# Attention megakernel: the sums over graph labels read contiguous runs, ScalarE fills them, and some weight work and table loads change tiles

**Trace summary.** How to read it: one execution, slowest core, us unless ns; L and a number is a source line. 1 busy time by engine, 2 the same in 40 slices (tenths; PEclk the granted TensorE clock), 3 DMA queues, 4 the chain that set the end, 5 groups by cost and what they waited for, 6 DMA issues and landing times. The chain is left out here.

```text
span 2917.8 us, 68187 instructions
## 1 busy us (share of the span) xinstructions
PE 2843.4 (97%) x27746; PEld 2435.0 (83%) x27746; DVE 2216.7 (76%) x2955; ACT 1602.1 (55%) x3253; POOL 1050.4 (36%) x675
## 2 busy tenths in 40 slices
PE   8898999999999999999999999999999999989998
PEld 6788889999887777777777777777788999989998
DVE  4699986555536888888888888888577766687876
ACT  2566653332214777777777777777233565554442
POOL 1222110000001444444444444446556555573332
PEclk9999999999999999999999999999999999999999
DMA  7222236553695433333333333332564555587775
GB/s 240 79 99 67 95 128 225 213 217 102 217 317 152 117 88 88 89 88 90 94 89 92 92 89 88 89 96 88 188 245 141 206 203 198 218 291 227 242 241 173
DMA packets 277104, 445.06 MB, mean 153 GB/s; under 512 B 37848, under 2 KB 152696, under 8 KB 273224
## 3 DMA queue, kind: packets, MB, share of 16 engines
q1 hardware_dynamic: 267940, 434.48, 45.8%
q0 software_dynamic: 576, 6.29, 0.5%
q10 hardware_dynamic: 8292, 0.05, 0.2%
HBM read 266.99 MB, written 173.74 MB: 151 GB/s over the span
## 5 line engine op out<-in xcount | busy, mean ns | idle before, releaser
L1889 DVE TENSOR_REDUCE head_nm<-b_ps 128x1 f32<-128x1024 f32 x510 | 599.2, 1216 | 16.3 <-PE b_ps L1832 3.3
L1800 ACT ACTIVATE b_p<-b_ps,head_nm 128x1024 f32<-128x1024 f32 x510 | 562.2, 1112 | 0.0
L1861 PE MATMUL b_po<-b_pt,b_v 128*64 128x256 f32 x4096 | 498.4, 385 | 0.8 <-DVE b_pt L1909 0.8
L1805 ACT ACTIVATE b_pt<-b_tp_act 128x512 f32<-128x512 f32 x512 | 307.8, 601 | 307.9 <-PE b_tp_dve L1844 307.9
L1909 DVE COPY b_pt<-b_tp_dve 128x512 f32<-128x512 f32 x512 | 350.9, 686 | 116.6 <-PE b_tp_dve L1844 116.6
L1844 PEld LDWEIGHTS b_tp_act<-ident,b_p 64*128 64x128 f32 x4096 | 311.3, 138 | 125.0 <-issue 100.4
L1861 PEld LDWEIGHTS b_po<-b_pt,b_v 128*64 128x64 f32 x4096 | 271.9, 136 | 128.6 <-ACT b_pt L1805 0.9
L1844 PE MATMUL b_tp_act<-ident,b_p 64*128 64x64 f32 x4096 | 347.3, 225 | 2.4 <-issue 2.4
L1844 PE MATMUL b_tp_dve<-ident,b_p 64*128 64x64 f32 x4096 | 347.8, 225 | 0.0
L1844 PEld LDWEIGHTS b_tp_dve<-ident,b_p 64*128 64x128 f32 x4096 | 311.5, 138 | 9.1
L2389 POOL TENSOR_TENSOR d_blocks<-d_blocks 128x512 f32<-128x512 f32 x124 | 181.8, 1466 | 112.2 <-ACT d_blocks L2441 105.6
(11 more groups left out here) (444 smaller groups left out, 7605.7 us busy)
## 6 DMA issues: line engine op xcount, KB each, us to landing
b_raw_q<-q_t SPq DMA_DIRECT2D x124, 256.0 KB, 4.3
x_mlp_raw<-hidden_blocks SPq DMA_DIRECT2D x112, 256.0 KB, 3.7
d_x_second_raw<-hidden_blocks SPq DMA_DIRECT2D x112, 256.0 KB, 3.4
hidden_blocks<-d_blocks SPq DMA_DIRECT2D x32, 768.0 KB, 3.5
k_t<-p_out SPq DMA_DIRECT2D x64, 256.0 KB, 2.2
q_t<-p_out SPq DMA_DIRECT2D x64, 256.0 KB, 2.3
v_n<-p_out SPq DMA_DIRECT2D x64, 256.0 KB, 3.5
b_v<-v_n SPq DMA_DIRECT2D x32, 512.0 KB, 3.9
```

Of the source, the lines that this page charges most:

```text
L1800: act.activation(pr[k % 4][:], ps[k % 2][:], ACT.Exp, bias=nm[:, k % 4:k % 4 + 1], accum_out=rs[:, n:n + 1]).then_inc(exp_done, 1)
L1805: act.activation(dst, src, ACT.Copy).then_inc(t_out[0], 1)
L1861: mm = pe.matmul(po[rows, (blk % 2) * 2 * P:(blk % 2 + 1) * 2 * P], vt[u][:, kc, rows], pt[blk % 2][h][:, kc, :], start=(kc == 0), stop=(k ...
L1889: dve.tensor_reduce(nm[:, k % 4:k % 4 + 1], ps[k % 2][:], axis=AX.X, op=ALU.max, negate=True).then_inc(max_done, 1)
```

**Timings so far.**

- median of 3 runs: 2922.01 us (2920.53 to 2923.34)
- profiled execution: 2919.6 us, span 2917.8 us
- busy over the span: TensorE 97%, VectorE 76%, ScalarE 55%, GpSimd 36%
- busy from 104 to 410 us (the graph stage): TensorE 283.08, VectorE 270.77, ScalarE 193.42, GpSimd 58.33 us

**Task.**

```python
for d in range(2):
    A = adj_f if d == 0 else jnp.swapaxes(adj_f, 1, 2)
    A = A[:, :, :NONGT, :]                  # [B, N, 20, 11]
    cond = A.sum(-1)
    vb = A @ w_bias + b_bias
    output = output + _gat_attention(self_feat, cond, vb, Wq[d], bq[d], Wk[d], bk[d], Wout[d], bout[d])
...
    mask = cond_adj[:, :, None, :] > 0
    aff = jnp.where(mask, aff, NEG) + label_bias[:, :, None, :]
    w = jax.nn.softmax(aff, axis=-1)
```

**Patch.**

`prod` becomes [neighbour, label], a new tile `labels` holds the labels as floats in the same order, and ScalarE writes both ahead of one signal; VectorE's two sums follow that signal and read runs of 11. The mask's small operation moves behind both sums. The weight work has other tiles, and the tables of the next graph are loaded two tiles later (`tables` issues 28 small DMAs from the sync queue, in the same order as the loads of x and labels; the weights `load_w` are issued at k = 5, before and after).

```diff
-    W_HIGH = {7: (0, 0), 9: (0, 1), 11: (0, 2), 13: (0, 3), 15: (1, 0), 18: (1, 1), 20: (1, 2), 23: (1, 3)}
-    W_SUM = {7: (0, 0), 8: (0, 2), 14: (1, 0), 15: (1, 2)}
-    W_REST = {9: (0, 0), 10: (0, 1), 12: (0, 2), 16: (0, 3), 17: (1, 0), 19: (1, 1), 21: (1, 2), 24: (1, 3)}
+    W_HIGH = {7: (0, 0), 11: (0, 1), 13: (0, 2), 15: (0, 3), 18: (1, 0), 20: (1, 1), 22: (1, 2), 23: (1, 3)}
+    W_SUM = {7: (0, 0), 9: (0, 2), 14: (1, 0), 15: (1, 2)}
+    W_REST = {11: (0, 0), 13: (0, 1), 17: (0, 2), 18: (0, 3), 20: (1, 0), 22: (1, 1), 23: (1, 2), 24: (1, 3)}
     SPLIT = {k: divmod(n + KC, KC) for n, k in enumerate((1, 2, 3, 4, 8, 10, 12, 14, 16, 17, 19, 21))}
...
-    TAB_AT = 5
+    TAB_AT = 7
...
+        labels = sb("labels", [P, HJ, L0])
...
             def weighted(k):
                 act.wait_ge(adj_in[k % 2], 16 * (k // 2 + 1))
                 act.wait_ge(prod_read, k)
+                act.copy(labels[:], adj[k % 2][:].rearrange("p l j -> p j l"))
                 for l in range(L0):
-                    i = act.activation(prod[:, l, :], adj[k % 2][:, l, :], ACT.Copy, scale=wrow[:, l:l + 1])
+                    i = act.activation(prod[:, :, l], adj[k % 2][:, l, :], ACT.Copy, scale=wrow[:, l:l + 1])
                 i.then_inc(prod_done, 1)
...
             def bias(k):
 
                 s = sm[k % 2]
-                dve.wait_ge(adj_in[k % 2], 16 * (k // 2 + 1))
-                link(dve.reduce_sum(s[:, 1, :], adj[k % 2][:].rearrange("p l j -> p j l"), axis=AX.X))
-                dve.tensor_scalar(s[:, 2, :], s[:, 1, :], 0.0, NEG, ALU.is_le, ALU.mult)
                 dve.wait_ge(prod_done, k + 1)
-                link(dve.reduce_sum(s[:, 0, :], prod[:].rearrange("p l j -> p j l"), axis=AX.X))
+                dve.reduce_sum(s[:, 1, :], labels[:], axis=AX.X)
+                link(dve.reduce_sum(s[:, 0, :], prod[:], axis=AX.X))
+                link(dve.tensor_scalar(s[:, 2, :], s[:, 1, :], 0.0, NEG, ALU.is_le, ALU.mult))
                 dve.sem_inc(prod_read, 1)
                 i = dve.scalar_tensor_tensor(out=s[:, 3, :], in0=s[:, 0, :], scalar=wrow[:, L0:L0 + 1], in1=s[:, 2, :],
                                              op0=ALU.add, op1=ALU.add)
```

More of the change, by code:

```diff
@@ L166, in first_tile @@
         at("bd0", [P, NC0, HC * D0]), [at("x5%d" % n, [P, (KC + 1) * P]) for n in range(2)], at("xh0", [P, (KC + 1) * P], F32R),
-        at("xl0", [P, KC * P], F32R), [at("adj%d" % n, [P, L0, HJ], I32) for n in range(2)], at("prod", [P, L0, HJ]),
+        at("xl0", [P, KC * P], F32R), [at("adj%d" % n, [P, L0, HJ], I32) for n in range(2)], at("prod", [P, HJ, L0]),
         [at("sm%d" % n, [P, 4, HJ]) for n in range(2)], at("rs", [P, 2]), at("x_copy", [P, F]), at("wrow", [P, L0 + 1]),
@@ L366, in _ @@
                     for m in range(L0):
-                        i = act.activation(first.prod[:, m, :], first.adj[0][:, m, :], ACT.Copy, scale=first.wrow[:, m:m + 1])
+                        i = act.activation(first.prod[:, :, m], first.adj[0][:, m, :], ACT.Copy, scale=first.wrow[:, m:m + 1])
                     i.then_inc(first.prod_done, 1)
@@ L601, in _ @@
             dve.wait_ge(first.prod_done, 1)
-            dve.reduce_sum(z[:, 0, :], first.prod[:].rearrange("p l j -> p j l"), axis=AX.X).then_inc(first.step, 1)
+            dve.reduce_sum(z[:, 0, :], first.prod[:], axis=AX.X).then_inc(first.step, 1)
             dve.wait_ge(first.step, 3)
```

**Predicted.** The prediction took a VectorE-ScalarE loop in the graph stage as the bound, TensorE close behind. Loop +28 us, less 18 us (weight work 8, row wait 10), gave +10 us: 2932 us, range 2919 to 2946.

**After the run.** New time over old: 1.0115, so slower.

The kernel takes 2956.61 us after the change (median of 4, 2954.95 to 2958.47) against 2922.2 us before: a ratio of 1.0115, 95% interval 1.0102 to 1.0128. It is 34 us slower. The direction was forecast, the size was not: 2932 us was predicted, and 2956.6 lies above the range.

A forecast was written before the change was run, and what follows sets the result against it.

The forecast's parts named there:

- The loop sets the period, and its gain or loss reaches the end: Graph stage: a loop through VectorE and ScalarE sets the period, TensorE close behind; later stages are TensorE's.
- VectorE would wait for the products and for the copy before both sums: Graph stage: the label sum, which filled VectorE's 0.93 us gap before the products' end, now waits with the products' sum.
- The copy costs 0.65 us in the loop: ScalarE's new label copy: 0.5 us by the exponential's 0.74 for 640 elements, say 0.65 with strides.
- The mask, the sums and the rest behind the products take 2.3 us: VectorE behind the products: two contiguous sums of about 0.6 us each, the separately linked mask and the tail, 2.3 us.
- Away from the splits, the weight work gives back 8 us: VectorE's weight subtractions, 2375 ns where 1.4 us is expected, and weight sums give back about 8 us away from GpSimd's splits.
- The wait of 8.8 us for rows queued behind tables and weights goes, for 10 us: The 8.77 us wait for rows goes with tables two tiles later; with its after-effects, -10 us.
- 28 forecast: Graph-stage loop: 3.9 us instead of 3.0, 0.9 longer over 31 tiles, +28 us.
- the contention: VectorE's weight work meeting GpSimd's splits: moving it away was to give back about 8 us.

**Why the direction was right and the size wrong.**

**The main cause.** The change lengthens a loop through two engines by about 1.32 us in each of 30 tiles of the graph stage: VectorE's add, maximum and subtraction, ScalarE's exponential, row sum, copy of the labels and products, VectorE's sums, and the next add. A plain tile went from 8.63 to 9.95 us. The largest part is the new copy on ScalarE, ahead of the products, for whose end VectorE stands still: 0.97 us a tile, 29 us in all. The rest lies behind the products: the label sum and the mask's operation now follow them, and the mask's waits for GpSimd's add, 0.35 us a tile; and the last operation of the bias, so delayed, now runs into GpSimd's splits, 5 us more than they cost before. Moving the same copy ahead of the exponential, where ScalarE was waiting anyway, took the kernel from 2956.6 to 2929.4 us. Without the copy, with VectorE summing the labels and making the mask itself while the products are made, the rest of the change ran in 2910.7 us, 12 us faster than the kernel before. So it is neither the strided writing of the products nor the moved weight work or tables that made it slow.

**Where VectorE's saving went.** Each sum fell from 1.0 us to 0.6. The label sum had cost nothing before, since it ran while the products were made (VectorE was ready 0.93 us before they were). The products' sum was followed by small operations that wait for GpSimd's add to the output, which starts when the products are done and takes 1.3 us. In the run without the copy, where that sum was 0.4 us shorter and the loop otherwise as before, the operation behind it took 0.95 us instead of 0.57: it ended with the add, as before.

**Step by step.**

- *The loop sets the period, and its gain or loss reaches the end.* Right. From the first add to the last the stage grew by 34.8 us, the kernel by 34.4.
- *VectorE would wait for the products and for the copy before both sums.* Right: 56.1 us of new waiting in 30 tiles, where 1.4 us had been.
- *The copy costs 0.65 us in the loop.* Too small. It took 1.03 us by itself and delayed the products by 0.92 us from start to start. It had been priced by a contiguous activation, of 0.74 us for 640 elements, with 0.15 added for strides. The eleven product instructions, which now write with a step of 44 bytes, went from 2.50 to 2.55 us together. Over 30 tiles the products' delay of 0.97 instead of 0.65 is 10 us.
- *The mask, the sums and the rest behind the products take 2.3 us.* Too small: 2.48 us in a plain tile. The two sums were sized rightly, at 0.6 us each; that leaves 1.1 us for the mask's operation and what follows it, with no wait for GpSimd among them. The mask's operation waits for GpSimd's add and takes 0.65 us; with the add cut to 8 columns it took 0.18 us and the kernel 2941.6 us.
- *Away from the splits, the weight work gives back 8 us.* This step failed. The weight subtractions did fall from 2375 to 1226 ns, but the splits now held up another operation of VectorE, in all 12 tiles: the last one of the bias, 1.61 us instead of 0.26. In the kernel before, eight splits met weight work, which took about 1.4 us longer each time; the other four met mostly the add that reads the logits from PSUM, and cost 0.4 us or less where that can be read. The account went from about 11 us to 16.3 us, so the term was +5 instead of -8. With the splits cut to 8 columns the changed kernel took 2942.1 us. With the weight work back in its old tiles the subtractions still took 1225 ns: the moves gained nothing there, as the split is over when VectorE, itself held up, comes to the weights. What brought the small operation under the split is the order behind the products, not the time of the copy: with the copy ahead of the exponential it still took 1.62 us beside a split. Without the copy, and with the label sum and the mask ahead of the products' end again, it was over before the split began, and the splits cost 4 us in all where they had cost 11. So most of the forecast gain was there to be had, but not with the label sum and the mask behind the products; which of the two does it was not separated.
- *The wait of 8.8 us for rows queued behind tables and weights goes, for 10 us.* Right: 10.2 us in the trace, of which a new wait of 0.8 us, two tiles later, takes back a little. With the weight work and the tables in their old tiles a wait of 6.1 us came back, and the kernel took 2965.6 us.

The loop was undersized by 12 us (28 forecast, 40 measured), the contention by 13 us. Together they are, within a microsecond, the difference between the 10 us forecast and the 34 us measured. Both misses were on the slow side, so the direction did not hang on them.

**What holds VectorE's operations beside GpSimd.** In these runs an operation of VectorE with two SBUF inputs, or a `tensor_scalar` from SBUF to SBUF, that begins during one of GpSimd's adds or splits isn't done before that ends. A small one ends with it: 113.19 + 1.61 against 113.18 + 1.57. A weight subtraction that began with a split at 204.10 did most of its work after it and took 2.62 us instead of 1.23. A reduction beside the same add keeps its 0.60 us. The Trainium skill (SBUF — State Buffer, "Who interferes with whom") has this as an exclusive lock of a shared port pair, "Issue order, not op shape, decides who blocks", with reductions never contending. The traces agree as far as they go: in every such case here GpSimd began first and VectorE waited; no run shows the other order. By that rule the shortened reductions could not have been slowed, but what follows them could.

A sum over labels 160 bytes apart took 1.00 us for 440 elements, and 0.60 us side by side. The Trainium skill (Advanced Engine Details and Errata, "SBUF Cachelines") says that accesses which each hit another line of 16 bytes pay a penalty; the trace agrees for VectorE.

**What stays open.** Whether the copy's 1.03 us comes from its read step of 160 bytes or from the conversion of integers wasn't tried: no run copies contiguous integers. The clock granted to TensorE was 0.95 instead of 0.98 from 104 to 407 us, but VectorE's wait for logits was no larger in that stretch, so it is not part of the loss.

**What to carry to other kernels.**

Work that is moved off a busy engine has to be followed along the loop between the engines, not counted as busy time. Here the sum had been free in the shadow of the other engine's work, and its replacement stood in front of that work; the same copy, issued where its engine waits, left the products' end where it had been (3.80 us behind the exponential's start, 3.76 before the change). An operation that is moved behind another one moves into new neighbours too: the label sum and the mask, put behind the products, brought the small operation after them under GpSimd's splits. Before an operation is shortened, look at what the one after it will meet, and when contending work is moved away from an engine's long operation, look at which small one takes its place.

**What had not been expected of the hardware.**

- A 40-element operation of VectorE that takes 0.18 us alone took 0.65 us beside the end of a GpSimd add and 1.55 us beside a whole split. Small operations pay the full remainder of GpSimd's instruction, so their place matters as much as that of large ones.
- ScalarE took 1.03 us to copy 440 integers with a step of 160 bytes to contiguous floats, where its pass over 512 contiguous floats took 0.62 us.
